# Graph layer on one core: first chunk of 12 tiles, three row blocks interleaved, small-pass scales for 2048 rows

### What is the reference?

```python
# x 8192x128, adj 8192x8192, W1 128x16, W2 16x128x128, b 16x128, all float32
node = h @ W1                                # 8192 x 16
hw = jnp.einsum('nc,kcf->nkf', h, W2)        # 16 products of a row with 128 x 128
x = jnp.einsum('nk,nkf->nf', node, hw)       # the "mix": products weighted by node
x = adj @ x                                  # 8192 x 8192 by 8192 x 128
x = x + node @ b
return layernorm(h + relu(x))                # over the 128 features
```

### What does the change do?

The chunks are 12, 12, 16 and 24 tiles instead of 8, 16, 16 and 24. Within the first chunk the first three row blocks (three accumulators) take each pair of tiles in turn instead of one block after another; the adjacency is laid out in that order on the host. The sequence is counted in half-pairs: 14 steps come ahead of the first pair, then one in 1.5 half-pairs until step 38, then one in 6 half-pairs; the other engines' work is placed anew. The scales of the first 2048 rows instead of 1024 come from 32-column passes. Node columns are still made for all rows, for the bias.

```diff
-CHUNKS = (8, 16, 16, 24)
+CHUNKS = (12, 12, 16, 24)
-LEAD = 22
-EARLY = 54
-BEHIND = 7
+LEAD = 14
+EARLY = LEAD + 2 * CHUNKS[0]
+BEHIND = 14
-DIRECT = 2
+DIRECT = 4
...
+    where = [(0, blk, 2 * n) for n in range(CHUNKS[0] // 2) for blk in range(ACCS)]
     for c, size in enumerate(CHUNKS):
-        for blk in range(NB):
-            first.append(len(where))
+        for blk in range(0 if c else ACCS, NB):
             where += [(c, blk, base[c] + 2 * n) for n in range(size // 2)]
+    unit = [NB * c + blk for c, blk, _ in where]
+    begin = [unit.index(u) for u in range(UNITS)]
+    done = [PAIRS - unit[::-1].index(u) for u in range(UNITS)]
...
     def pos(j):
         if j < EARLY:
-            return 2 * (j - LEAD)
-        return 2 * (EARLY - LEAD) + 13 * (j - EARLY) // 4
+            return 3 * (j - LEAD) // 2
+        return 3 * (EARLY - LEAD) // 2 + 6 * (j - EARLY)
+    def pos_d(j):
+        return pos(j) + (1 if j < EARLY else 2)
     def taken(j):
-        return pos(j) + min(BEHIND, 3 + max(0, pos(j) + 6) // 24)
+        return pos(j) + min(BEHIND, 3 + max(0, pos(j)) // 8)
+    def mix_at(tile):
+        return burst_at(tile) + (4 if 2 * tile < EARLY else 6)
...
     def drain_at(u):
-        for x in range(first[u + 1] + 4, first[u + 1] + 8):
-            if x in burst_of and u >= NB:
-                return x
-        return first[u + 1] + 5
+        for t in range(2 * done[u] + 8, 2 * done[u] + 16):
+            if t in burst_of and u >= NB:
+                return t
+        return 2 * done[u] + (6 if u < ACCS else 10)
...
-    node_of.update({4 + 3 * h: h for h in range(DIRECT)})
+    node_of.update({4: 0, 7: 1, 15: 2, 22: 3})
...
-        direct_bank = bank[0]
+        direct_bank = [bank[0], bank[0], bank[7], bank[7]]
... GpSimd
-                if w < TILES and 0 <= burst_at(w) < PAIRS:
-                    pool.wait_ge(lo_done, burst_at(w) + 1)
+                if w < TILES and 0 <= burst_at(w) < 2 * PAIRS:
+                    pool.wait_ge(lo_done, burst_at(w) // 2 + 1)
-                if w + 9 < TILES:
-                    lo_of_x(w + 9)
+                if 2 * HT <= w + 8 < TILES:
+                    lo_of_x(w + 8)
... ScalarE
-                if j in (12, 16):
-                    hi_part((j - 12) // 4)
+                if j in (9, 12):
+                    hi_part((j - 9) // 3)
... VectorE
             def direct_scales(h):
                 dve.wait_ge(direct_done, h + 1)
+                if h >= 2:
+                    dve.wait_ge(scaled_done, KA * HT * (h - 1))
+                    dve.wait_ge(added, KV * HT * (h - 1))
... TensorE
             def make_node(h):
-                if h > DIRECT:
+                if 2 <= h < DIRECT:
+                    pe.wait_ge(node_ready, h + 1)
+                if h >= 3:
                     pe.wait_ge(nT_hi_done, h)
                     pe.wait_ge(nT_lo_done, h)
+                if h > DIRECT:
                     pe.wait_ge(node_turned, P // SQ * (h - DIRECT))
             def make_direct(h):
+                if h >= 3:
+                    pe.wait_ge(nT_hi_done, h)
+                    pe.wait_ge(nT_lo_done, h)
... the loop
-                if x in step_at:
-                    step_a(step_at[x])
-                if x - 1 in step_at:
-                    step_d(step_at[x - 1])
+                if t in step_d_at:
+                    step_d(step_d_at[t])
+                if t in step_at:
+                    step_a(step_at[t])
```

More of the change, by code:

```diff
@@ L76, in graph_norm_kernel @@
     base = [sum(CHUNKS[:c]) for c in range(len(CHUNKS))]
-    first = []
-    where = []
+    where = [(0, blk, 2 * n) for n in range(CHUNKS[0] // 2) for blk in range(ACCS)]
     for c, size in enumerate(CHUNKS):
-        for blk in range(NB):
-            first.append(len(where))
+        for blk in range(0 if c else ACCS, NB):
             where += [(c, blk, base[c] + 2 * n) for n in range(size // 2)]
-    first.append(PAIRS)
-    chunk_end = [first[NB * (c + 1)] for c in range(len(CHUNKS))]
+    unit = [NB * c + blk for c, blk, _ in where]
+    begin = [unit.index(u) for u in range(UNITS)]
+    done = [PAIRS - unit[::-1].index(u) for u in range(UNITS)]
+    chunk_end = [done[NB * (c + 1) - 1] for c in range(len(CHUNKS))]
     def pos(j):
         if j < EARLY:
-            return 2 * (j - LEAD)
-        return 2 * (EARLY - LEAD) + 13 * (j - EARLY) // 4
+            return 3 * (j - LEAD) // 2
+        return 3 * (EARLY - LEAD) // 2 + 6 * (j - EARLY)
+    def pos_d(j):
+        return pos(j) + (1 if j < EARLY else 2)
     def taken(j):
-        return pos(j) + min(BEHIND, 3 + max(0, pos(j) + 6) // 24)
+        return pos(j) + min(BEHIND, 3 + max(0, pos(j)) // 8)
     def burst_at(tile):
         return taken(2 * tile + 5)
+    def mix_at(tile):
+        return burst_at(tile) + (4 if 2 * tile < EARLY else 6)
     step_at = {pos(j): j for j in range(STEPS)}
+    step_d_at = {pos_d(j): j for j in range(STEPS)}
+    mix_of = {mix_at(t): t for t in range(TILES)}
     taken_at = {taken(j): j for j in range(STEPS)}
@@ L103, in graph_norm_kernel @@
     START = pos(0)
-    assert len(taken_at) == STEPS
+    assert len(taken_at) == len(step_d_at) == STEPS and len(mix_of) == TILES
     def drain_at(u):
-        for x in range(first[u + 1] + 4, first[u + 1] + 8):
-            if x in burst_of and u >= NB:
-                return x
-        return first[u + 1] + 5
+        for t in range(2 * done[u] + 8, 2 * done[u] + 16):
+            if t in burst_of and u >= NB:
+                return t
+        return 2 * done[u] + (6 if u < ACCS else 10)
     drain_of = {drain_at(u): u for u in range(UNITS)}
@@ L126, in bias_unit @@
     def bias_unit(h):
-        return next(u for u in range(h, UNITS, NB) if first[u] >= pos(8 * h - 4) + 4)
+        return next(u for u in range(h, UNITS, NB) if 2 * begin[u] + 4 >= pos(8 * h - 4) + 8)
     bias_at = {bias_unit(h): h for h in range(HALVES)}
     bias_order = sorted(bias_at)
+    bias_pair = {begin[u] + 2: u for u in bias_at}
     node_of = {8 * h - 5: h for h in range(DIRECT, HALVES)}
-    node_of.update({4 + 3 * h: h for h in range(DIRECT)})
+    node_of.update({4: 0, 7: 1, 15: 2, 22: 3})
     direct_of = {8 * h - 3: h for h in range(1, DIRECT)}
@@ L248, in node_ps @@
         def node_ps(h):
-            return node_bank[min(h, DIRECT)]
+            return node_bank[min(h, 2)]
         def wait_drained(engine, u):
@@ L337, in _ @@
                 x = 2 * (i - AR) + 2
-                while halves < HALVES and x >= burst_at(HT * halves - 14) + 3:
+                while halves < HALVES and 2 * x >= burst_at(HT * halves - 14) + 6:
                     load_x(halves)
                     halves += 1
-                if rows < NB and x >= first[LAST + rows - 1] + 10:
+                if rows < NB and x >= begin[LAST + rows - 1] + 10:
                     load_rows(rows)
@@ L484, in copy_out @@
                     act.wait_ge(b_lo_done, 2)
-                act.wait_ge(used, first[u + 1])
+                act.wait_ge(used, done[u])
                 nc.scalar.copy(acc_sb[:, u], acc[u % ACCS][:]).then_inc(copied, 1)
@@ L522, in _ @@
                 nc.scalar.copy(w2_hi[:, w], w2_sb[:, w]).then_inc(w2_hi_done, 1)
[L523 to L538, removed]
+            ends = {2 * done[LAST + e]: e for e in range(NB)}
+            for t in range(START, 2 * (PAIRS + 16)):
+                if t % 2 == 0 and AHEAD <= t // 2 < PAIRS:
+                    hi_part(t // 2)
+                if t in taken_at:
+                    mix_step(taken_at[t])
+                if t in mix_of:
+                    hi_of_mix(mix_of[t])
+                if t in drain_of and drain_of[t] < NB:
+                    copy_out(drain_of[t])
+                if t - 22 in ends and ends[t - 22] < END:
+                    deviation(ends[t - 22])
+                if t - 26 in ends and ends[t - 26] < END:
+                    normalise(ends[t - 26])
+                if t - 30 in ends and ends[t - 30] < END:
+                    store(ends[t - 30])
             for half in range(2):
@@ L558, in direct_scales @@
                 dve.wait_ge(direct_done, h + 1)
-                both = direct_bank[:, P * h:P * (h + 1)].rearrange("p (t s k) -> p t k s", t=HT, s=2)
+                if h >= 2:
+                    dve.wait_ge(scaled_done, KA * HT * (h - 1))
+                    dve.wait_ge(added, KV * HT * (h - 1))
+                both = direct_bank[h][:, P * h:P * (h + 1)].rearrange("p (t s k) -> p t k s", t=HT, s=2)
                 nc.vector.tensor_reduce(node[:, h % 2], both, mybir.AxisListType.X, ALU.add).then_inc(node_ready, 1)
@@ L622, in drain @@
                 c, blk = divmod(u, NB)
-                dve.wait_ge(used, first[u + 1] - (SPLIT if u == UNITS - 1 else 0))
+                dve.wait_ge(used, done[u] - (SPLIT if u == UNITS - 1 else 0))
                 wait_drained(dve, u - NB)
@@ L723, in _ @@
             nc.vector.tensor_tensor(xT_lo[:, 1], xT[:, 1], xT_hi[:, 1], ALU.subtract).then_inc(x_lo_dve, 1)
```

(79 more changed lines are left out.)

### Where does the old version spend its time?

One profiled execution on the slowest core, in us unless ns is written; L12 is line 12 of the kernel. 1 busy time (PEld: TensorE's weight loads), 2 busy tenths in 40 slices (PEclk: granted clock), 3 DMA queues, 4 the chain that ended last, 5 costly groups with the idle time before them and its releaser, 6 DMA issues.

```text
span 909.8 us, 12935 instructions
## 1 busy us (share of the span) xinstructions
PE 899.9 (99%) x3994; PEld 739.6 (81%) x3994; DVE 855.2 (94%) x1417; ACT 726.2 (80%) x1261; POOL 285.3 (31%) x259
## 2 busy tenths in 40 slices
PE   9899999999999999999999999999999999999997
PEld 6688888888888888888888888888888888888886
DVE  7899999999989999999999989889999999999997
ACT  7888888887777777777778877777788788788785
POOL 5775655554424425342345242222000000000000
PEclk9999999999999999999999999999999999999999
DMA  8176776787887777787877777778999999999992
GB/s 329 27 273 252 283 291 254 265 308 268 321 308 298 292 307 296 288 301 284 313 280 305 289 289 296 299 279 340 401 374 414 407 400 402 410 395 402 415 406 85
DMA packets 44852, 283.04 MB, mean 311 GB/s; under 512 B 4976, under 2 KB 5488, under 8 KB 12016
## 3 DMA queue, kind: packets, MB, share of 16 engines
q1 hardware_dynamic: 42336, 278.09, 79.4%
q10 hardware_dynamic: 2448, 4.13, 1.2%
HBM read 278.00 MB, written 4.19 MB: 310 GB/s over the span
## 4 chain that ended last, share of the span: by engine, by line
PE 95%; DVE 2%; ACT 1%; issue 1%; DMA 0%; POOL 0%; SPq 0%; DVEq 0%; ACTq 0%
PE bank L869 25%; PE bank L864 25%; PE bank L866 25%; PE bank L822 6%; PE bank L828 6%; PE bank L823 6%; PE bank L921 1%; PE bank L780 1%; DVE lo_ring L553 1%; DVE part L603 1%; ACT hi_ring L462 0%; DMA acc_sb<-W 0%; PE bank L909 0%; DVE parts L571 0%; ACT o_sb L505 0%
## 5 line engine op out<-in xcount | busy, mean ns | idle before, releaser
L553 DVE TENSOR_TENSOR lo_ring<-a_ring,hi_ring 128x1024 fp32r<-128x1024 f32 x512 | 611.4, 1233 | 34.7 <-ACT hi_ring L462 33.2
L462 ACT CAST hi_ring<-a_ring 128x1024 fp32r<-128x1024 f32 x512 | 530.4, 1057 | 114.3 <-PE bank L869 113.8
L864 PE MATMUL bank<-hi_ring,mix_lo 128*128 128x512 f32 x1018 | 397.5, 390 | 0.0
L866 PE MATMUL bank<-hi_ring,mix_hi 128*128 128x512 f32 x1018 | 396.2, 389 | 0.0
L869 PE MATMUL bank<-lo_ring,mix_hi 128*128 128x512 f32 x1018 | 313.6, 389 | 0.2 <-DVE lo_ring L553 0.2
L869 PEld LDWEIGHTS bank<-lo_ring,mix_hi 128*128 128x128 f32 x1018 | 191.1, 188 | 40.4 <-DVE lo_ring L553 0.7
L866 PEld LDWEIGHTS bank<-hi_ring,mix_hi 128*128 128x128 f32 x1018 | 191.2, 188 | 39.2
L864 PEld LDWEIGHTS bank<-hi_ring,mix_lo 128*128 128x128 f32 x1018 | 191.1, 188 | 39.2
L370 POOL TENSOR_TENSOR scaled<-scaled 128x512 f32<-128x512 f32 x64 | 83.1, 1299 | 327.6 <-DVE lo_ring L553 321.9
L443 ACT ACTIVATE scaled<-bank,node 128x128 f32<-128x128 f32 x512 | 145.7, 371 | 20.5 <-PE bank L828 17.3
L603 DVE SCALAR_TENSOR_TENSOR part<-bank,node,part 128x128 f32<-128x128 f32 x384 | 105.1, 341 | 2.0 <-PE bank L828 1.4
(11 more groups left out here) (64 smaller groups left out, 281.9 us busy)
## 6 DMA issues: line engine op xcount, KB each, us to landing
a_ring<-adj SPq DMA_DIRECT2D x256, 1024.0 KB, 5.4
x_blk<-x_rows SPq DMA_DIRECT2D x16, 256.0 KB, 5.1
xT<-x_cols SPq DMA_DIRECT2D x15, 256.0 KB, 5.0
out<-o_sb ACTq DMA_DIRECT2D x15, 256.0 KB, 7.3
acc_sb<-W SPq DMA_DIRECT2D x4, 256.0 KB, 4.6
acc_sb<-first SPq DMA_DIRECT2D x1, 320.0 KB, 3.2
out<-o_sb ACTq DMA_DIRECT2D x1, 128.0 KB, 1.7
acc_sb<-b SPq DMA_DIRECT2D x1, 64.0 KB, 5.4
```

Source lines behind the costliest of these rows:

```text
L462: nc.scalar.copy(hi_ring[:, x % RING], a_ring[:, i % AR, 2 * (x % 2):2 * (x % 2) + 2]).then_inc(hi_done, 1)
L553: nc.vector.tensor_tensor(lo_ring[:, x % RING], a_ring[:, i % AR, 2 * (x % 2):2 * (x % 2) + 2], hi_ring[:, x % RING], ALU.subtract).then_i ...
L864: nc.tensor.matmul(sums, mix_lo[:, slot(t + n)], hi_ring[:, s, n], start=(x == first[u] and n == 0), stop=False)
L866: nc.tensor.matmul(sums, mix_hi[:, slot(t + n)], hi_ring[:, s, n], start=False, stop=False)
```

### What were the times without the change?

| | |
|---|---|
| median of 3 runs | 911.28 us |
| profiled execution, its span | 911.52 us, 909.8 us |
| busy: TensorE, VectorE, ScalarE, GpSimd | 899.9, 855.2, 726.2, 285.3 us |
| ScalarE hi of a pair, x512 | 530.4 us busy (1.04 each) |
| VectorE complete of a tile, 8 to 60 us, x10 | 4.0 us busy |
| GpSimd first fold of a tile, x64 | 83.1 us busy |

### What was predicted before the run?

TensorE was taken to bound the kernel nearly everywhere, leaving gains only in the first 50 us. 911.3 - 3.7 (early idle) + 1.6 (small passes) - 0.5 (those in idle time) + 0.5 (new stalls) = 909.2 us, range 906.2 to 913.2.

### What happened to the run time?

New time over old: 1.0894, so slower.

The changed kernel takes 993.15 us (991.23 to 993.74) against 911.2 us before: ratio 1.0894, interval 1.088 to 1.0908. It is 82 us slower, and the forecast was 909.2.

A forecast was written before the change was run, and what follows sets the result against it.

The forecast's parts named there:

- behind 50 us TensorE has no idle time that counts: TensorE, busy 899.9 of 909.8 us, was said to have no idle time worth winning after 50 us until the tail.
- the pairs and products keep their number: Claim that the change leaves TensorE's count of adjacency pairs and products as it was.
- 0.5 us of short stalls: Allowance of 0.5 us added for new short stalls in the 24 steps at 0.75 pair each.
- the dense stretch: 24 steps at 0.75 pair each; per step TensorE needs 2.39 us, ScalarE 2.26, VectorE 2.2 and a little, so it fits.
- The early stall: In the first 50 us TensorE waited 1.93 us for VectorE's combining; most of a 4.2 us pool, say 3.7, should go.
- the slow stretch behind it: After the early stall about eight matmuls ran 0.43 us apart instead of 0.23, some 1.6 us of the pool.
- the smaller gaps up to 50 us: TensorE's gaps between 30 and 50 us, 0.26 + 0.40 = 0.66 us of the pool.
- The small passes: Two more blocks of eight small TensorE passes, 0.35 + 0.45 us a block, 1.6 us in all, partly in idle time.
- 5 to 8% to spare: Room claimed for ScalarE (2.26 us) and VectorE (2.2 and a little) against TensorE's 2.39 us a step.
- The way to the other side: Busy engines let TensorE run dry each third pair, clock falls: 24 steps cost 6 us, about 915; slower by over 0.3%: 0.13.

### Why was the prediction wrong?

**The step that failed.** The forecast said that behind 50 us TensorE has no idle time that counts, that the pairs and products keep their number, and that only the first 50 us had anything to win; as a cost it allowed 0.5 us of short stalls in the dense stretch, the 24 half-tile steps after the first pair. It looked at each engine's load and put nothing on the order of GpSimd's work, where the change also moves the split of each x tile into its hi and lo parts from nine tiles ahead to eight. The loss of 82 us lies between 60 and 600 us: two of the twelve new waits of TensorE (3.37 and 2.79 us) in the dense stretch, ten (44.8 us) behind it, where the forecast expected nothing.

**The main cause.** GpSimd works in rounds, one for each mix tile: a pacing wait until VectorE has made the lo part of a certain adjacency pair, two folds, then the split of an x tile. Split one tile later, the last quarter of each x block of 512 rows comes into a round that TensorE's node pass (the product that makes the block's node columns) has to wait for: it stands until the pacing wait opens, two folds are done and the tile is split. For the blocks 7 to 15 the pacing wait opens only when VectorE has made lo parts six pairs ahead of TensorE, that is, when the ring of six is full to its last place: nine waits of 4.38 us. For the blocks 4 to 6 it opens two to four pairs ahead, and the waits were 3.37, 2.79 and 5.39 us. That is 51.0 us in all. Behind them the granted clock falls to 1.2 GHz for some microseconds and matmuls come 0.43 us apart instead of 0.23; TensorE's busy time grows by 31.8 us. The sum, 82.8 us, is the growth of the span (82.2) but for 0.6 us that other waits lost. With the split alone put back to nine tiles ahead the changed kernel took 911.23 us, 0.9988 of the kernel before on the same chip, and the twelve waits were gone. The kernel before with only that line changed took 980.24 us in one run, 67 us more. With the split eight tiles ahead, but ahead of the pacing wait in its round, the kernel took 912.82 us (ratio 1.0008, 0.9995 to 1.0021): it is the chain in front of the split that costs, not the split's place among the tiles. With the split between the pacing wait and the folds it took 950.62 us, with nine waits of 2.35 us: each link of the chain has its own share.

**The early stall.** The forecast said that TensorE's early stall of 1.93 us, the slow stretch behind it and the smaller gaps up to 50 us, 4.2 us in all, would mostly go. They did: in the changed kernel 0.69, 0.48 and 0.38 us of waits are left between 18 and 60 us, and with the split put back 0.18 us, at a clock of 1.00 throughout.

**The small passes.** The 32-column passes that give the scales of the third and fourth block were forecast at 0.35 + 0.45 us a block, and the chain of the changed kernel shows 0.35 and 0.45 us for the third. That holds; the 0.38 us above is a wait of the fourth block's passes for the split of an x tile.

**The dense stretch.** In the 24 steps at three quarters of a pair each ScalarE and VectorE were said to have 5 to 8% to spare. The rows with the split put back, from 60 to 90 us, show less for VectorE (9.74, 9.94 and 9.76 of 10 us; columns: stretch, length, then busy us of TensorE, its weight loads, VectorE, ScalarE and GpSimd, the granted clock, DMA share, GB/s):

```profile
60.00:70.00 10.00, 9.29 (x41) 7.72 (x42) 9.74 (x27) 7.54 (x23) 7.26 (x10) 1.00 0.56 188
70.00:80.00 10.00, 10.00 (x45) 8.08 (x44) 9.94 (x24) 9.79 (x27) 4.29 (x8) 1.00 0.43 166
80.00:90.00 10.00, 9.81 (x43) 7.80 (x42) 9.76 (x24) 8.13 (x24) 8.68 (x9) 1.00 0.62 202
```

TensorE lost 0.73 + 0.19 us there by waits on VectorE's combining (its scaling and adding of products), where 0.5 us had been allowed. Small, but VectorE's room was not there.

**The sum without the moved split.** The forecast was 2.1 us less than before; the change with the split put back measured a ratio of 0.9988 (0.9979 to 0.9998), 1.1 us less, between 0.2 and 1.9. The direction held and the size was about half; of the 1.0 us that is missing the dense stretch took 0.4, and the rest is no larger than the interval.

**The way to the other side.** The forecast named one at 915 us, with TensorE running dry and its clock falling. That is how the time was lost, but the forecast placed it in the dense stretch, with ScalarE, VectorE and GpSimd at over 90%. Where most of it was lost they were not: from 200 to 300 us of the changed kernel VectorE was busy for 79.77 us, ScalarE for 69.79 and GpSimd for 36.84. An order of waits did it.

### What carries over to other kernels?

When a change moves where an engine does some work, follow every consumer of that work and write down, in one common count (here pairs), when the producer's gate opens and when the consumer asks; if the gate wants a ring filled ahead of a consumer that stands still, the margin is the ring's depth and no more. A wait put in to pace an engine becomes a data wait for all that comes behind it in that engine's order, so what another engine needs soon belongs ahead of it. For an idle time that the profile puts down to "issue" in front of an instruction with semaphore waits, ask which engine's work ended just before (here the split at 342.83, TensorE's start at 342.93), and test it by moving that work.

### What did the runs show of the hardware?

**GpSimd and VectorE slow each other.** The first fold of a tile took 1.26 us with VectorE off its lo parts and, with the pacing wait three pairs shorter, 3.32 us beside a row of them. In that run GpSimd's busy time was 102.8 us above the changed kernel's and VectorE's 44.7, for the same instructions. With the split at nine tiles ahead, splits of an x tile took 0.46 us or, over lo parts, 3.96. The Trainium skill, in "SBUF — State Buffer", section "SBUF: two separate sides", says that these two engines share a port pair which one instruction holds to itself while the other engine's waits, for a VectorE operation with two SBUF inputs against a GpSimd operation that reads SBUF. The trace agrees in kind: the lo part and the fold are such operations, and in these rows both engines' operations come out longer (a lo part took 2.16 us with the pacing wait one pair shorter, 1.23 undisturbed). A GpSimd operation can stay out over more than one lo part: the split of 3.96 us began at 235.64 us and ended at 239.60, and three lo parts ran from 235.59 to 239.28.

**The clock behind a wait of the same length.** With the split between the pacing wait and the folds nine waits were 2.35 us long. Behind three of them the granted clock stayed at 1.00 (28 matmuls in 6.26 us from 415.74), behind six it fell to 1.2 GHz for part of the stretch (19 matmuls in 6.00 us from 223.00, mean clock 0.72). So the cost of such a wait is 2.35 us or some two microseconds more, and what decides it no run here shows. Behind waits of 4.38 us in the changed kernel it fell: mean clock 0.64, 0.64, 0.65 and 0.73 over the six to seven microseconds behind four of them.
